# Cross-attention's closing projections: taken by pairs of batches and placed among the last seventeen slots of a three-block kernel

## The chip, the cores and the metric

The kernel runs on one core of a Trainium2 chip. The metric is the device time of one execution in microseconds. Engines are named as in the profile: PE is TensorE (PEld its weight loads), DVE VectorE, ACT ScalarE, POOL GpSimd and SP SyncE, which here only issues DMAs.

## The reference

Three residual blocks follow each other on x, eight batches of 64 rows of 512 features: cross-attention to a context of 1601 rows per batch (16 heads of 64), causal self-attention (16 heads of 32), and a feed-forward block with quantised weights. Only the first block is changed:

```python
xn = _layernorm(x, ln_gamma, ln_beta)
q = (xn @ w_q).reshape(B, SQ, NUM_HEADS, DIM_HEAD)
k, v = jnp.split(context @ w_kv, 2, axis=-1)
scores = jnp.einsum('bqhd,bkhd->bhqk', q * SCALE, k)
attn = jax.nn.softmax(scores, axis=-1)
out = jnp.einsum('bhqk,bkhd->bqhd', attn, v).reshape(B, SQ, INNER)
return (out @ w_out + b_out) * jnp.tanh(gate[0])
```

## The kernel before

The first block never forms keys and values. The prologue absorbs the key weights into the queries; after that the work is cut into 16 units (a batch and half of its 16 heads, 512 columns of head and query) of 13 tiles of 128 context rows (`KT`; the last has 65), 208 tiles in all. Each product is done in three matmuls on high and low parts (`split3`, L96 to L100): high by high, high by low, low by high.

The order of work is written out by **slots**, g = -17 to 207, the same numbering on all engines. In slot g PE computes the scores of tile g+17 (`t_scores`, 12 matmuls), transposes a context tile in units of even number (`t_tr`, L767), and multiplies the probabilities of tile g with the context rows (`t_pv`, 12 matmuls into banks 4 to 7). DVE in slot g subtracts the column maximum from tile g+2 (`v_sub`, L669), makes the low part of the probabilities of tile g+1 (`v_plo`, L676) and of the context rows of tile g+2 (`v_nat`, L682), and takes the running maximum (`v_max`, L664); ACT has the exponential (L615) and the high parts (L622, L629); POOL sums the exponentials (L744) and reduces over partitions (maximum L751, sum L757). Slots 191 to 207 have no scores left, only `t_pv`; slot 191 is where DVE subtracts from tile 193. At a unit's end the weighted sums of the context leave banks 4 to 7 (`out_of_pv`, L642), DVE inverts the 512 sums of keys (`v_invert`, L694) and multiplies the four pieces by them (`v_scale`, L701), and SP stores 1 MB to DRAM as `sums` (L582).

After slot 207 comes the **cross stage**. `cross_sp_early` (slot 192) has loaded the value weights, x, the bias and the gate. The sums come back from DRAM in N = 32 pieces of 128 x 1024, piece n = (j, c) with j a pair of heads and c a chunk of 128 features, all eight batches in one. ACT makes the high part (`piece_high`, L1017), DVE the low part, POOL where c = 3 (`piece_low`, L1040). PE multiplies them with the value weights (192 matmuls of 512 columns), `att_hi` and `att_lo` take the result apart, and 96 more matmuls apply the output weights (`product`), whose own high and low parts are made after the last piece. Between the last products PE transposes the quantised feed-forward weights (`w_group` 0 to 7, L1205; copied out by ACT, L1215). Then DVE adds x and starts the next layer norm. All engines meet at the end of this block of the program; the self-attention block starts there, with DVE at L190. Its projections wait for eight loads issued by POOL (L986, L988), and its first four `w_group`s for `w2q` (L975).

What sets the order is the queue of each engine: the wait of an instruction holds all behind it, on SP too.

```python
            if exists(g + 2):
                v_sub(dve, g + 2)
            if exists(g + 1):
                v_plo(dve, g + 1)
```

## Time and profile before

| | us |
|---|---|
| median of 3 runs | 1542.07 (1537.45 to 1543.13) |
| the profiled execution: its time | 1543.1 |
| its span, first to last instruction | 1541.3 |
| PE busy in it | 1418.6 (92%) |
| DVE busy in it | 1147.3 (74%) |
| ACT, POOL busy in it | 715.2 (46%), 461.2 (30%) |
| mean granted clock of PE | 0.959 of full |

Busy time of PE counts the overlapping ends of matmuls, so what a matmul costs is read from the distance of two starts. "[1.22 <-ACT p_hi L622]" behind a row is the idle time of that engine ahead of the instruction, and who ended it.

### The profile page before, as it was taken

The numbers are of one execution on the slowest core, as the hardware profiler recorded it, in microseconds if no ns is written. First come the engines' busy times: TensorE is split into PE (matmuls) and PEld (weight loads), VectorE is DVE, ScalarE is ACT, GpSimd is POOL, SyncE is SP. The second block draws the span as 40 slices with busy tenths as digits, with TensorE's granted clock in tenths as the row PEclk, the third lists the DMA queues.
The fourth block names the chain that finished last, engine by engine and source line by source line (L and its number), as shares of the span: only waits on it lengthen the run. The fifth ranks groups of instructions, "written<-read, shape, count | busy, mean of one in ns | idle before, by whom it ended". The sixth has DMA issues, their size and how long they took to land. (4 is left out here: it accounts for less than half of the span.)

```text
span 1541.3 us, 19329 instructions
## 1 busy us (share of the span) xinstructions
PE 1418.6 (92%) x6626; PEld 1118.6 (73%) x6626; DVE 1147.3 (74%) x1516; ACT 715.2 (46%) x1252; POOL 461.2 (30%) x352
## 2 busy tenths in 40 slices
PE   6999999999999999999999999999999977687358
PEld 4777888888888888887787778787878755565233
DVE  5455677777777777787778787877887767774976
ACT  4344444445445443544453535343534344644645
POOL 3322232423232233233323232332323233332510
PEclk9999999999999999999999999999999998897658
DMA  6462333343324233433352435243523254793000
GB/s 223 184 243 92 122 110 92 97 142 98 100 96 141 92 106 96 140 94 111 104 158 83 113 100 156 79 121 99 164 69 100 66 173 152 268 243 86 0 1 28
DMA packets 143425, 182.76 MB, mean 119 GB/s; under 512 B 12488, under 2 KB 82632, under 8 KB 143328
## 3 DMA queue, kind: packets, MB, share of 16 engines
q1 hardware_dynamic: 140640, 178.90, 36.7%
q0 software_dynamic: 2688, 2.62, 1.0%
q8 instruction: 54, 0.88, 0.2%
q14 instruction: 43, 0.35, 0.1%
HBM read 147.40 MB, written 36.70 MB: 119 GB/s over the span
## 5 line engine op out<-in xcount | busy, mean ns | idle before, releaser
L744 POOL TENSOR_TENSOR acc<-scores,acc 128x512 f32<-128x512 f32 (+1 forms) x176 | 257.2, 1461 | 620.2 <-ACT scores L615 413.2
L615 ACT ACTIVATE scores<-scores 128x512 f32<-128x512 f32 (+1 forms) x208 | 131.5, 632 | 606.0 <-DVE scores L669 606.0
L676 DVE TENSOR_TENSOR p_lo<-scores,p_hi 128x512 fp32r<-128x512 f32 (+1 forms) x208 | 216.3, 1040 | 252.4 <-ACT p_hi L622 252.4
L98 PE MATMUL psum<-p_hi,nat_hi 128*128 128x512 f32 (+1 forms) x832 | 339.7, 408 | 27.7 <-DVE p_lo L676 26.7
L98 PE MATMUL psum<-aq_hi,ct_hi 128*128 128x512 f32 (+1 forms) x832 | 326.4, 392 | 2.3 <-DVE ct_lo L650 2.3
L100 PE MATMUL psum<-p_hi,nat_lo 128*128 128x512 f32 (+1 forms) x832 | 327.9, 394 | 0.0
L99 PE MATMUL psum<-p_lo,nat_hi 128*128 128x512 f32 (+1 forms) x832 | 326.9, 393 | 0.0
L100 PE MATMUL psum<-aq_hi,ct_lo 128*128 128x512 f32 (+1 forms) x832 | 324.7, 390 | 0.0
L99 PE MATMUL psum<-aq_lo,ct_hi 128*128 128x512 f32 (+1 forms) x832 | 324.5, 390 | 0.0
L98 PEld LDWEIGHTS psum<-p_hi,nat_hi 128*128 128x128 f32 (+1 forms) x832 | 158.1, 190 | 69.3 <-DVE p_lo L676 39.4
L98 PEld LDWEIGHTS psum<-aq_hi,ct_hi 128*128 128x128 f32 (+1 forms) x832 | 152.9, 184 | 42.3 <-DVE ct_lo L650 7.0
L100 PEld LDWEIGHTS psum<-p_hi,nat_lo 128*128 128x128 f32 (+1 forms) x832 | 157.7, 189 | 35.3
L99 PEld LDWEIGHTS psum<-p_lo,nat_hi 128*128 128x128 f32 (+1 forms) x832 | 158.6, 191 | 29.8
L100 PEld LDWEIGHTS psum<-aq_hi,ct_lo 128*128 128x128 f32 (+1 forms) x832 | 152.9, 184 | 36.6
L99 PEld LDWEIGHTS psum<-aq_lo,ct_hi 128*128 128x128 f32 (+1 forms) x832 | 153.0, 184 | 35.8
L682 DVE TENSOR_TENSOR nat_lo<-nat_raw,nat_hi 128x512 fp32r<-128x512 f32 (+1 forms) x208 | 168.5, 810 | 1.6 <-ACT nat_hi L629 1.6
L669 DVE TENSOR_TENSOR scores<-scores,mb 128x512 f32<-128x512 f32 (+1 forms) x208 | 162.3, 780 | 0.0
L664 DVE TENSOR_TENSOR mx<-scores,mx 128x512 f32<-128x512 f32 (+1 forms) x176 | 139.4, 792 | 25.5 <-ACT scores L610 25.5
L610 ACT ACTIVATE scores<-psum 128x512 f32<-128x512 f32 (+1 forms) x208 | 120.6, 580 | 45.8 <-PE psum L100 45.7
L629 ACT ACTIVATE nat_hi<-nat_raw 128x512 fp32r<-128x512 f32 (+1 forms) x208 | 128.1, 616 | 1.0 <-DMA nat_raw<-in_ctx 1.0
L622 ACT ACTIVATE p_hi<-scores 128x512 fp32r<-128x512 f32 (+1 forms) x208 | 128.0, 615 | 0.0
L757 POOL PARTITION_ALL_REDUCE rec<-acc x16 | 53.7, 3358 | 100.2 <-issue 100.2
(199 smaller groups left out, 1534.9 us busy)
## 6 DMA issues: line engine op xcount, KB each, us to landing
nat_raw<-in_ctx SPq DMA_DIRECT2D x192, 256.0 KB
rawt<-in_ctx SPq DMA_DIRECT2D x96, 256.0 KB
aq_raw<-in_L_ffn_w SPq DMA_DIRECT2D x64, 256.0 KB, 3.1
ctx_sums<-ostage SPq DMA_DIRECT2D x16, 1024.0 KB, 5.9
sums_raw<-ctx_sums SPq DMA_DIRECT2D x32, 512.0 KB, 6.8
absorbed_q<-stage SPq DMA_DIRECT2D x32, 448.0 KB, 3.0
aq_raw<-absorbed_q SPq DMA_DIRECT2D x56, 256.0 KB, 3.7
w_quantised<-w_out SPq DMA_DIRECT2D x32, 128.0 KB, 2.9
```

The lines of the kernel that those rows point to most:

```text
L98: mm(out, wh, xh, start=first, stop=False)
L99: mm(out, wh, xl, start=False, stop=False)
L100: return mm(out, wl, xh, start=False, stop=last)
L610: act.activation(scores[0:r, n % SCORES, :], banks[n % 2][0:r, :], ACT.Copy).then_inc(s_out, 1)
L615: act.activation(scores[0:r, n % SCORES, :], scores[0:r, n % SCORES, :], ACT.Exp).then_inc(s_exp, 1)
L622: act.activation(p_hi[0:r, n % PTILES, :], scores[0:r, n % SCORES, :], ACT.Copy).then_inc(s_phi, 1)
L629: act.activation(nat_hi[0:r, n % NATS, :], nat_raw[0:r, n % NATS, :], ACT.Copy).then_inc(s_nhi, 1)
L664: dve.tensor_tensor(mx[0:r, u % 2, :], scores[0:r, n % SCORES, :], before, ALU.max).then_inc(s_mx, 1)
L669: dve.tensor_tensor(scores[0:r, n % SCORES, :], scores[0:r, n % SCORES, :], mb[0:r, u % 2, :], ALU.subtract).then_inc(s_sub, 1)
L676: dve.tensor_tensor(p_lo[0:r, n % PTILES, :], scores[0:r, n % SCORES, :], p_hi[0:r, n % PTILES, :], ALU.subtract).then_inc(s_plo, 1)
L682: dve.tensor_tensor(nat_lo[0:r, n % NATS, :], nat_raw[0:r, n % NATS, :], nat_hi[0:r, n % NATS, :], ALU.subtract).then_inc(s_nlo, 1)
L744: pool.tensor_tensor(acc[0:r, u % 2, :], scores[0:r, n % SCORES, :], before, ALU.add).then_inc(s_sum, 1)
```

## The change

These things change.

- **The cross stage goes by pairs of batches.** The sums come back in Q = 64 pieces q = (t, j, h): t a pair of batches, j a pair of heads, h a half of the feature chunks; a piece is 128 x 2 x 256. The value projection of a group v = q // 2 is 12 matmuls of 256 columns, 384 in all, into banks 0 and 1 by turns; `out_rows` applies the output weights to the 128 rows of t, still 96 matmuls of 512 columns, into banks 2 and 3.
- **Three of four pairs go into slots.** Pieces 0 to 47 are taken three a slot in slots 191 to 206 (`pieces_at`), their low parts one slot earlier; the rows of output follow 4, 3 or 2 slots behind. The last pair (pieces 48 to 63) comes after slot 207, since its batches end there.
- **The scaling moves behind the value projection.** `v_invert` and `v_scale` are gone from every unit; `store_sums` runs at slot 1 of the next unit and not at slot 9. The sums of keys are stored (`store_den`), inverted in compact form in two small steps (`v_compact`), and spread over partitions by 14 DMAs of 64 x 8 x 64 elements (`load_inverse`); the last batch is inverted in place (`v_inverse_last`, 64 x 256 a piece, twice two). `att_scale` multiplies a group by them, two instructions of 64 x 128 out of PSUM, and `att_low` one of 128 x 128.
- **Every fourth low part (q % 4 == 3) is POOL's.**
- **The loads move.** The value weights are loaded at slot 171 and taken apart in slots 179 to 186, x and the bias at slot 177; the output weights at slot 191 and taken apart in slots 194 to 197. The gate is loaded in the prologue, where DVE now waits for three small loads in place of two. `w1q` and `w2q` are loaded after the last piece, and POOL issues the self-attention weights after its last low part.
- `w_group` 0 to 7 stand behind the last values, and the last `out_rows` behind `w_group` 0.
- The ring of score tiles has 18 places, not 19.

```diff
-SCORES = KT + LEAD + 2
+SCORES = KT + LEAD + 1
...
         pool.wait_ge(s_sum, (KT - 1) * (u + 1))
-        if u:
-            pool.wait_ge(s_o, C * u)
+        if u == UNITS - 1:
+            pool.wait_ge(s_rb7, 2)
+        elif u:
+            pool.wait_ge(s_dst, 16 * u)
...
-    by_pool = lambda n: n >= C and n % C == C - 1
...
+    by_pool = lambda q: q % 4 == 3
...
+    def load_sums(sp, q):
+        t, j, h = group_of(q)
+        if q == 0:
+            sp.wait_ge(s_sc, TILES - KT + RAWS)
+            sp.wait_ge(s_st, 16 * 4 * (RT - 1))
+        if t == RT - 1:
+            sp.wait_ge(s_st, 16 * (UNITS - 1 if j < J // 2 else UNITS))
+        if q >= RAWS:
+            sp.wait_ge(s_used, q - RAWS + 1)
+        sp.dma_start(sraw[q % RAWS][:, :, :], sums_cols[j, :, 2 * h:2 * h + 2, 2 * t:2 * t + 2, :].rearrange("p c b n -> p c (b n)")
+                     ).then_inc(s_ld[q % RAWS], 16)
...
+    def load_inverse(sp, t):
...
+        for e in range(2):
+            r = slice(DH * e, DH * (e + 1))
+            for b in range(1 if t == RT - 1 else 2):
+                src = rden_dram.rearrange("b (j e q) -> b e j q", e=2, q=SQ)[2 * t + b, e, :, :]
+                sp.dma_start(rb[t][r, :, b, :], src.unsqueeze(0).to_broadcast([DH, J, SQ])).then_inc(s_rb[t], 16)
...
+    def v_inverse_last(dve, half):
+        dve.wait_ge(s_den, UNITS - 1 + half)
+        dve.wait_ge(s_sc, TILES)
+        for e in range(2):
+            r = slice(DH * e, DH * (e + 1))
+            dve.reciprocal(rb[RT - 1][r, half * (J // 2):(half + 1) * (J // 2), 1, :],
+                           rec[r, :].rearrange("p (j e q) -> p e j q", e=2, q=SQ)[:, e, :, :]).then_inc(s_rb7, 1)
...
+    def load_wo(sp):
         sp.wait_ge(s_sc, TILES)
...
         sp.wait_ge(s_mb, UNITS)
...
+        src = A["L0_xattn_w_out"].rearrange("(i j p) d -> p i j d", i=2, p=P)
+        for i in range(2):
+            sp.dma_start(wo_raw[:, i, :, :], src[:, i, :, :]).then_inc(s_wo[i], 16)
...
+        eng.wait_ge(s_hi_r, q + 1)
+        eng.tensor_tensor(slo[q % RAWS][:, :, :], sraw[q % RAWS][:, :, :], shi[q % RAWS][:, :, :], ALU.subtract).then_inc(s_lo[by_pool(q)], 1)
+    def values(pe, q):
+        t, j, h = group_of(q)
+        v = q // 2
+        if q == 0:
+            pe.wait_ge(s_out, TILES)
+            pe.wait_ge(s_wv_lo, 2 * C)
+        if h == 0 and v >= 2:
+            pe.wait_ge(s_scaled, 2 * (v - 1))
+        wait_low(pe, q)
+        w = slice((j % (J // 2)) * P, (j % (J // 2) + 1) * P)
+        i = 2 * j // J
+        for k in range(2):
+            c = 2 * h + k
+            ins = split3(pe.matmul, banks[v % 2][:, 0:256], wv_hi[i][:, c, w], wv_lo[:, i, c, w],
+                         shi[q % RAWS][:, k, :], slo[q % RAWS][:, k, :], c == 0, c == C - 1)
+        ins.then_inc(s_used, 1)
+    def att_scale(dve, v):
+        t, j = v // J, v % J
+        dve.wait_ge(s_used, 2 * (v + 1))
+        if t < RT - 1:
+            dve.wait_ge(s_rb[t], 16 * 4)
+        else:
+            dve.wait_ge(s_rb[t], 16 * 2)
+            dve.wait_ge(s_rb7, 2 if j < J // 2 else 4)
+        if v >= 4:
+            dve.wait_ge(s_at_lo, v - 3)
+        for e in range(2):
+            r = slice(DH * e, DH * (e + 1))
+            dve.tensor_tensor(tmp[r, v % 4, :].rearrange("p (b q) -> p b q", b=2),
+                              banks[v % 2][r, 0:256].rearrange("p (b e q) -> p e b q", b=2, e=2)[:, e, :, :],
+                              rb[t][r, j, :, :], ALU.mult).then_inc(s_scaled, 1)
+    def att_high(act, v):
+        act.wait_ge(s_scaled, 2 * (v + 1))
+        if v >= ATS:
+            act.wait_ge(s_w, v - ATS + 1)
+        act.activation(at_hi[:, v % ATS, :], tmp[:, v % 4, :], ACT.Copy).then_inc(s_at_hi, 1)
+    def att_low(dve, v):
+        dve.wait_ge(s_at_hi, v + 1)
+        dve.tensor_tensor(at_lo[:, v % ATS, :], tmp[:, v % 4, :], at_hi[:, v % ATS, :], ALU.subtract).then_inc(s_at_lo, 1)
...
+    def out_rows(pe, v):
+        t, j = v // J, v % J
+        if t == 0:
+            pe.wait_ge(s_wo_lo, j + 1)
+        if j == 0 and t >= 2:
+            pe.wait_ge(M["s_x1"], t - 1)
+        if v == 0:
+            pe.wait_ge(s_ct_lo, KT * NB)
+        pe.wait_ge(s_at_lo, v + 1)
+        split3(pe.matmul, banks[2 + t % 2], at_hi[:, v % ATS, :], at_lo[:, v % ATS, :],
+               wo_hi[2 * j // J][:, j % (J // 2), :], wo_lo[:, 2 * j // J, j % (J // 2), :], j == 0, j == J - 1).then_inc(s_w, 1)
...
+    def add_cross(dve, t):
+        dve.wait_ge(s_w, J * (t + 1))
+        if t == 0:
+            dve.wait_ge(s_yb, RT)
+        dve.scalar_tensor_tensor(out=x1[:, t, :], in0=banks[2 + t % 2], scalar=gate[:, 1:2], in1=xr[:, t, :],
+                                 op0=ALU.mult, op1=ALU.add).then_inc(M["s_x1"], 1)
+        dve.wait_ge(M["s_x1"], t + 1)
...
+    def pieces_at(g):
+        i = g - E0
+        return range(PER * i, min(PER * (i + 1), (RT - 1) * GROUP)) if i >= 0 else ()
+    def finished_at(g):
+        return [q // 2 for q in pieces_at(g) if q % 2]
+    def rows_at(g):
+        return [v for v in range((RT - 1) * J) if E0 + max((2 * w + 1) // PER + LAG[w // J] for w in range(v + 1)) == g]
...
+    def cross_pe_slot(pe, g):
+        for q in pieces_at(g):
+            values(pe, q)
...
+    def cross_act_slot(act, g):
+        n = g - (E0 - 12)
...
+        for q in pieces_at(g + 1):
+            piece_high(act, q)
+        for v in finished_at(g - 1):
+            att_high(act, v)
+        for j in (2 * (g - E0 - 3), 2 * (g - E0 - 3) + 1):
+            if 0 <= j < J:
+                wo_high(act, j)
...
+    def cross_dve_early(dve, g):
+        for v in finished_at(g - 1):
...
+            att_scale(dve, v)
...
+    def cross_dve_slot(dve, g):
...
+        for q in pieces_at(g + 1):
+            if not by_pool(q):
+                piece_low(dve, q)
+        for v in finished_at(g - 1):
+            att_low(dve, v)
+        for j in (2 * (g - E0 - 3), 2 * (g - E0 - 3) + 1):
+            if 0 <= j < J:
+                wo_low(dve, j)
+        if g == E0 + 9:
+            v_inverse_last(dve, 0)
+        for t in range(RT - 1):
+            if J * (t + 1) - 1 in rows_at(g - 1):
+                add_cross(dve, t)
...
+        if g == E0 - 2:
+            load_compact(sp, 1)
+            for q in range(RAWS):
+                load_sums(sp, q)
+            load_inverse(sp, 0)
+        if g == E0:
+            load_inverse(sp, 1)
+            load_wo(sp)
+        if g == E0 + 2:
+            store_compact(sp, 1)
+        if g == E0 + 6:
+            load_inverse(sp, RT - 1)
+        if g == E0 + 8:
+            load_inverse(sp, 2)
+        for q in pieces_at(g - 1):
+            load_sums(sp, q + RAWS)
...
+    def cross_sp_end(sp):
+        store_sums(sp, UNITS - 1)
+        for q in range(FIRST_LATE + RAWS, Q):
+            load_sums(sp, q)
+        sp.wait_ge(s_pv, TILES)
+        sp.wait_ge(s_sum, (KT - 1) * UNITS)
         sp.dma_start(M["w1q"][:, :, :], dram["w1q"].rearrange("c p d -> p c d")).then_inc(M["s_wq_in"][0], 16)
...
+    def cross_dve_end(dve):
         out_of_pv(dve, UNITS - 1, 1)
...
+        for v in finished_at(TILES - 1):
+            att_scale(dve, v)
+            att_low(dve, v)
+        for v in range(LAST, RT * J):
+            for q in (2 * v, 2 * v + 1):
+                if not by_pool(q):
+                    piece_low(dve, q)
+            if v == LAST + 2:
+                add_cross(dve, RT - 2)
+            if v == LAST + J // 2 + 1:
+                v_inverse_last(dve, 1)
+            if v > LAST:
+                att_scale(dve, v - 1)
+                att_low(dve, v - 1)
+        att_scale(dve, RT * J - 1)
+        att_low(dve, RT * J - 1)
+        add_cross(dve, RT - 1)
...
+    def cross_pe_end(pe):
+        for g in range(TILES, TILES + LAG[0] + 1):
+            for v in rows_at(g):
+                out_rows(pe, v)
+        for v in range(LAST, RT * J):
+            for q in (2 * v, 2 * v + 1):
+                values(pe, q)
+            if v > LAST:
+                out_rows(pe, v - 1)
+        for s in s_raw:
+            pe.wait_ge(s, 2 * UNITS)
+        for n in range(HC // 2):
+            w_group(pe, M, banks, n)
+            if n == 0:
+                out_rows(pe, RT * J - 1)
```

SyncE's queue around slot 191. Before, in slot 192 (`nat_raw` is a context tile, `ctx_sums` the stored sums):

```order
L555 DMA nat_raw<-in_ctx 128x512
L947 DMA wv_raw<-in_L_xattn_w_kv 128x4x1024
L949 DMA rawt<-in_x 128x4x512
L951 DMA b_out<-in_L_xattn_b_out 128x512
L952 DMA gate<-in_L_xattn_gate 128x1
L555 DMA nat_raw<-in_ctx 128x512 x10
```

and with the change, slots 191 to 193 (`inverse_119` is the inverse of pair 1, `wo_raw` the output weights):

```order
L560 DMA nat_raw<-in_ctx 128x512
L989 DMA inverse_119<-inverse_sums 64x8x64 x4
L1017 DMA wo_raw<-in_L_xattn_w_out 128x4x512 x2
L560 DMA nat_raw<-in_ctx 128x512
L954 DMA sums_raw_106<-ctx_sums 128x2x256
L954 DMA sums_raw_107<-ctx_sums 128x2x256
L954 DMA sums_raw_108<-ctx_sums 128x2x256
```

The first pieces that slot 193 multiplies, 6 to 8, are now queued behind the output weights.

VectorE's queue in one of the last slots, before (two slots):

```order
L669 TENSOR_TENSOR scores<-scores,mb 128x512
L676 TENSOR_TENSOR p_lo<-scores,p_hi 128x512
L682 TENSOR_TENSOR nat_lo<-nat_raw,nat_hi 128x512
L669 TENSOR_TENSOR scores<-scores,mb 128x512
L676 TENSOR_TENSOR p_lo<-scores,p_hi 128x512
L682 TENSOR_TENSOR nat_lo<-nat_raw,nat_hi 128x512
```

and with the change (slot 197, one slot):

```order
L675 TENSOR_TENSOR scores<-scores,mb 128x512
L1085 TENSOR_TENSOR att_scaled<-psum,inverse_118 64x128 x2
L1085 TENSOR_TENSOR att_scaled<-psum,inverse_119 64x128 x2
L682 TENSOR_TENSOR p_lo<-scores,p_hi 128x512
L688 TENSOR_TENSOR nat_lo<-nat_raw,nat_hi 128x512
L1054 TENSOR_TENSOR sums_lo_115<-sums_raw_109,sums_hi_103 128x512
L1054 TENSOR_TENSOR sums_lo_116<-sums_raw_110,sums_hi_104 128x512
L1097 TENSOR_TENSOR at_lo<-att_scaled,at_hi 128x128 x2
L1037 TENSOR_TENSOR wo_lo<-wo_raw,wo_hi_128 128x512 x2
```

`att_scale` stands between the subtraction and `v_plo`, all else behind the low part of the context rows.

## Rows read from the trace of the kernel before

**Rows 1.** Busy time by stretch (from:to, busy of each engine, granted clock, DMA share, GB/s).

```profile
170.00:1170.00 1000.00, 992.86 (x4525) 805.44 (x4524) 780.98 (x1008) 458.17 (x862) 302.59 (x186) 1.00 0.37 111
...
1229.00:1301.00 72.00, 51.67 (x182) 38.00 (x182) 53.01 (x62) 30.56 (x52) 25.80 (x16) 0.88 0.41 131
...
1321.00:1372.00 51.00, 44.67 (x180) 34.43 (x180) 44.65 (x37) 33.46 (x39) 23.84 (x13) 0.96 0.89 314
```

**Rows 2.** Timeline of TensorE, a slot in the middle (start, us, engine, line, operation).

```profile
300.54 0.39 PE L98 MATMUL psum<-aq_hi,ct_hi 128*128 128x512 f32 x1
...
305.98 0.39 PE L98 MATMUL psum<-aq_hi,ct_hi 128*128 128x512 f32 x1
```

**Rows 3.** TensorE slots with transposes; then the weight loads, grouped by form.

```profile
183.72 0.60 PE L767 MATMUL psum<-ident,rawt 128*128 128x128 f32 x4
...
189.63 0.60 PE L767 MATMUL psum<-ident,rawt 128*128 128x128 f32 x4
...
L99 PEld LDWEIGHTS psum<-p_lo,nat_hi 128*128 128x128 f32 x768 | 146.5, 191 | 27.5
```

**Rows 4.** Timeline of VectorE in the last 17 slots, and one of its groups there.

```profile
1231.04 0.68 DVE L669 TENSOR_TENSOR scores<-scores,mb 128x512 f32<-128x512 f32 x1
1232.93 0.69 DVE L676 TENSOR_TENSOR p_lo<-scores,p_hi 128x512 fp32r<-128x512 f32 x1 [1.22 <-ACT p_hi L622]
1233.54 0.68 DVE L682 TENSOR_TENSOR nat_lo<-nat_raw,nat_hi 128x512 fp32r<-128x512 f32 x1
1234.14 1.53 DVE L669 TENSOR_TENSOR scores<-scores,mb 65x512 f32<-65x512 f32 x1
...
1279.27 1.74 DVE L694 RECIPROCAL rec<-rec 128x256 f32<-128x256 f32 x1
...
1294.97 1.34 DVE L676 TENSOR_TENSOR p_lo<-scores,p_hi 128x512 fp32r<-128x512 f32 x1 [1.22 <-ACT p_hi L622]
...
1300.61 0.68 DVE L676 TENSOR_TENSOR p_lo<-scores,p_hi 65x512 fp32r<-65x512 f32 x1
...
L998 DVE TENSOR_TENSOR wv_lo<-wv_raw,wv_hi 128x1024 fp32r<-128x1024 f32 x4 | 6.6, 1650 | 0.3 <-ACT wv_hi L994 0.3
```

**Rows 5.** GpSimd, the SyncE queue and ScalarE around the loads of the stage's weights.

```profile
1233.91 1.98 POOL L751 PARTITION_ALL_REDUCE mb<-mx  x1 [5.76 <-issue]
...
1234.63 0.85 SPq L947 DMA_DIRECT2D wv_raw<-in_L_xattn_w_kv  x1
...
1248.34 0.63 ACT L629 ACTIVATE nat_hi<-nat_raw 128x512 fp32r<-128x512 f32 x1 [0.95 <-DMA nat_raw<-in_ctx]
```

**Rows 6.** DMA issues from 1200 us on: count, KB each, median us to landing.

```profile
ctx_sums<-ostage SPq DMA_DIRECT2D x3, 1024.0 KB, 5.8
wv_raw<-in_L_xattn_w_kv SPq DMA_DIRECT2D x1, 2048.0 KB, 8.9
...
w1q<-w_quantised SPq DMA_DIRECT2D x1, 2048.0 KB, 21.8
...
sb<-in_L_attn_bo POOLq DMA_DIRECT2D x1, 128.0 KB, 22.1
```

**Rows 7.** VectorE, ScalarE and TensorE after the last slot.

```profile
1306.53 1.29 DVE L642 COPY ostage<-psum 128x512 f32<-128x512 f32 x2 [1.35 <-PE psum L100]
...
1354.91 1.41 DVE L1047 TENSOR_TENSOR at_lo<-psum,at_hi 64x512 fp32r<-64x512 f32 x2
...
1408.99 0.38 DVE L190 BATCH_NORM_AGGREGATE mv<-stats 128x2 f32<-128x6 f32 x4 [0.55 <-PEq L1123]
...
1398.17 5.61 ACT L1215 ACTIVATE w1t<-psum 128x1024 bf16<-128x1024 bf16 x6 [3.89 <-PE psum L1205]
...
1417.60 7.67 PE L1499 MATMUL psum<-sw,ht 128*128 128x512 bf16 x28 [0.56 <-ACT ht L1405]
```

**Rows 8.** Waits of TensorE in slots 0 to 190, longest first.

```profile
PE psum L98 <- DVE p_lo L676: 5.9, 10, 0.9
```

**Rows 9.** TensorE after a pause, in the last slots.

```profile
1277.71 0.80 PE L98 MATMUL psum<-p_hi,nat_hi 128*128 128x512 f32 x1 [3.69 <-DVE p_lo L676]
```

More of the change, by code:

```diff
@@ L921, in attention @@
-    (M["w1q"], M["w1t"]), _ = mem.run(mem.offset["sums_raw0"], (("w1q", [P, HC, D], BF16), ("w1t", [P, C, HID], BF16)))
+    E0 = TILES - AHEAD
+    RAWS = 6
+    ATS = 8
+    GROUP = 2 * J
+    Q = RT * GROUP
+    PER = 3
+    base, spare = mem.offset["ct_hi"], mem.next
+    KIB = 1024
+    at_base = lambda kib: base + kib * KIB
+    shi = [mem.put(f"sums_hi{i}", [P, 2, 256], F32R, at=at_base(2 * i)) for i in range(RAWS)]
+    sraw = [mem.put(f"sums_raw{i}", [P, 2, 256], F32, at=at_base(26 + 2 * i)) for i in range(RAWS)]
@@ L1607, in ffn @@
         ("both_scales", [P, 2], F32)))
-    assert end <= mem.offset["sb"]
+    assert end <= mem.offset["w1q"]
     s_sp, s_mt = sem("max_spread"), sem("spread_transposed")
```

406 lines of the change are left out of this document (176 added, 230 removed).

## The prediction

> **What bounds the kernel now.** I read four views, in this order: the busy times by stretch, TensorE's timeline, VectorE's timeline of the last slots, and the queues with their loads. The reader should see three regimes.
>
> In the slots with scores TensorE is the bound: 993 of 1000 us busy at the full clock, VectorE at 781 [rows 1]. A slot is 24 matmuls of 512 columns in 5.44 us, 0.227 us each [rows 2]. From slot 191 on only 12 matmuls (2.72 us) are left, and VectorE sets the pace: subtract, low part, low part, with 1.22 us of idling in the middle where it waits for ACT, 3.1 us in all [rows 4]. From 1231.0 to 1301.3 these 16 intervals take 70.3 us, TensorE busy for 51.7 of 72 [rows 1, 4]. Then comes the cross stage, to 1409.0 [rows 7], held up by low parts on VectorE and GpSimd and by the loads (DMA share 0.89, [rows 1]). So the last slots have room on TensorE, and none on VectorE beyond the 1.22 us.
>
> **Slots 0 to 190.** `v_scale` and `v_invert` leave VectorE. It isn't the bound here; what TensorE waits for `p_lo` is 5.9 us in 10 places [rows 8]. Against that, slots 177 to 186 gain the value weights' high and low parts, and the prologue waits for one more small load. I take 0 for the slots (between -5.9 and +4) and +0.5 for the prologue.
>
> **Slots 191 to 206.** TensorE adds 18 matmuls of 256 columns and 1.5 groups of output (4.5 matmuls of 512, 1.02 us). The trace has no matmul of 256 columns with this operand type. The nearest rows: a slot with four 128-column transposes is 5.91 us against 5.44, so 0.12 each [rows 2, 3], and 0.227 for 512 columns. Between these ends I take 0.125, half of the 512-column price plus a little: a slot becomes 2.72 + 18 x 0.125 + 1.02 = 6.0.
>
> The Trainium skill ("TensorE: Matmul & The Clock Gate", Part 3, "The mechanism") speaks against this: a weight load overlaps matmuls in flight only where its row group differs. All of these use every row, so load and matmul would add up. By the weight load's 0.191 us [rows 3] a 512-column matmul could then not start every 0.227 us, as it does [rows 2]; I go by the rows, and the other outcome is rival B.
>
> VectorE: of the 70.3 us some 14 are extras that the change moves: 6.6 for four low parts of the value weights, two inversions of 1.74 [rows 4], one pair of copies and two pairs of scaled pieces at 1.3 a pair (as the copies, [rows 7]). The other 56 / 16 = 3.5 is what a slot costs with its hand-overs. A low part of a piece is 128x512, whose pitch is 0.60 to 0.61 [rows 4]. Two a slot are VectorE's, but GpSimd's third costs it the same: a low part beside a GpSimd operation took 1.34 in place of 0.69 [rows 4]. So 3 x 0.6 = 1.8, and `att_low` 1.5 x 0.3 = 0.45. `att_scale` (64x128 out of PSUM, between 0.17, a quarter of 128x512, and the 0.70 of a 64x512, [rows 7]; I take 0.3) stands ahead of `p_lo` and lies in the 1.22 us gap. Sum 5.8. TensorE and VectorE come out nearly level; slot 6.0, sixteen of them 96.0.
>
> The skill ("SBUF — State Buffer", "Who interferes with whom") says that a VectorE instruction with two SBUF inputs contends with a GpSimd one that reads SBUF; the 1.34 agrees. Were GpSimd's pieces free, VectorE would save 16 x 0.6, about 10 us, which the level TensorE would mostly not let through.
>
> Extras on VectorE in this stretch: eight `wo_low` at 0.6 (4.8), two inversions in place (3.4, by the 1.74 of [rows 4]), two `add_cross` (2 x 2 x 0.7 = 2.8), copies of unit 14 (1.3): 12.3 in all.
>
> **The queue.** SP issues the first pieces at slot 189, then at slot 191 the output weights, 2 MB, which wait for the last maximum: the all-reduce ends at 1235.9 and `wv_raw`, which waits for the same now, is issued at 1234.6 [rows 5]. 2 MB take 8.9 us [rows 6], and everything SP has behind them (pieces 6 to 8) is held: they land at about 1248, wanted at 1240. That is +8, once, between 0 (if they are in ahead) and +12. The trace has a small one of this kind: ACT waits 0.95 for `nat_raw` at 1247.4, behind `wv_raw` [rows 5].
>
> So the slots end at 1231.0 + 0.7 (three low parts in slot 190 less two scalings) + 96.0 + 12.3 + 8.0 = 1348.0, and unit 15's copies start 5.2 us later, as before (1301.3 to 1306.5, [rows 4, 7]): 1353.2.
>
> **Last quarter.** Pieces 48 to 55 need only unit 14 and can start at once; from 56 on they need unit 15's store, 5.8 us [rows 6], covered by the first four groups. A group costs VectorE 2 x 0.6 + 2 x 0.3 + 0.3 = 2.1 and TensorE 12 x 0.125 + 0.68 = 2.2; nothing now fills the gaps of the chain load, high, low, product, scale, so I take 2.8 (2.2 to 3.5). `w1q` follows `load_sums(63)`, which waits for piece 57, five groups: copies 1.3 + 14.0 + `add_cross` 1.4 = 16.7, at 1370. It needs between 8.9 (`wv_raw`) and 21.8 us (as `w1q` now, with `w2q` and more around it, [rows 6]); I take 11, so 1381. Behind it eight `w_group`s of 0.94, as ACT's copies now [rows 7], and 0.9 to finish: 8.4. The last output is done by 1384 (three more groups from 1370). The block ends at about 1389.5, where it ended at 1409.0: -19.5.
>
> **Behind it.** GpSimd issues the self-attention loads only after piece 63, at about 1381; they took 22.1 us to land [rows 6], so 1403. The first projections stand 8.6 us behind the block's end (1409.0 to 1417.6, [rows 7]), then 1398: +5, between 0 and +9.
>
> **Sum.** -19.5 + 5 + 0.5 = -14.0. The profiled execution took 1543.1, 1.0 over the median, which makes 1529 either way within a microsecond. The likeliest case has its own range, 1520 to 1540 (queue 0 to 12, group 2.2 to 3.5, tail 0 to 9).
>
> **Rivals.**
> - **C, no queue stall and weights in time.** The stall of 8 needs the pieces wanted within 9 us of slot 191, and three are consumed a slot; if the slots are slower at first, it vanishes, and if the loads at the end take 17 us like less crowded ones, the 5 goes too: 1529 - 13 = 1516. For it: six loaded pieces are two slots' worth (12 us). Against: the ring has exactly these six. 0.22.
> - **B, matmuls of 256 columns cost nearly like 512.** A slot is then 2.72 + 18 x 0.227 + 1.02 = 7.8, +1.8 each. VectorE's extras partly fit in that room, so 16 x 1.8 - 12.3 - 4 = +12.5; the last quarter 8 x 0.6 = +4.8: 1546. For it: twice as many weight loads, each 0.191 in the rows [rows 3], against 0.125. Against: the transposes, with a load each, cost 0.12. 0.16. By the skill's rule of Part 3 it would be this case or worse.
> - **D, slower: the clock falls in the slots.** In the last slots now TensorE pauses for 3.69 us and its matmul then takes 0.80, twice the 0.39, at 1.2 GHz [rows 2, 9]; the granted clock of that stretch is 0.88 [rows 1]. If the new slots still have such pauses (waits for scaled groups, banks 0 and 1 by turns), a slot at 1.2 GHz takes 6.0 + 5.1 = 11.1. From three such slots on the gain of 14 is gone, and from five the kernel is over 0.5% slower; with six or seven 1560 to 1565. For it: four hand-overs between engines in each slot where there were two. Against: a TensorE busy for the whole slot had 1.00 in slots 0 to 190. 0.12.
>
> **How the numbers follow.** Forecast 0.50, C 0.22, B 0.16, D 0.12. Half a percent, about what a measurement of this kernel can tell from no change, is 7.7 us: bounds 1534.4 and 1549.8. The forecast's range lies to three quarters under 1534 and reaches 1540; C is faster altogether; B is half same, half slower, with a small part faster; D is mostly slower. Faster 0.60, same 0.24, slower 0.16. The range from 1508 (C with its bounds) to 1552 leaves out D and the far end of B.
>
> **What would show it.** In the profile after: the slots' 24 matmuls unchanged at 5.44; slots 191 to 206 at about 6.0 with TensorE over 0.9 busy and clock above 0.95 (D: below 0.8); 256-column matmuls every 0.125 (B: 0.2 or more); one wait of 5 to 10 us of ACT or DVE for a piece near 1240 (C: none); unit 15's copies near 1353; `w1q` landing near 1381 as what TensorE waits for; the block's end near 1390; the first projection waiting for its weights until about 1403. The forecast is wrong if the first slots with pieces take over 7 us without a load being late, or if slots 0 to 190 have changed in length.

## The result, and the profile after

The changed kernel takes 1533.8 us (median of 10 runs, 1532.4 to 1536.5) against 1541.0 for the kernel before on the same chip (10 runs, 1537.5 to 1543.1): a ratio of 0.9953, 95% interval 0.9943 to 0.9964. The forecast was 1529 us in 1508 to 1552. The two profiled executions stand 10.3 us apart (spans 1541.3 and 1531.0), and the medians 7.2: that of before took 1543.1, 2.1 over its median, and that of the changed kernel 1532.65, 1.1 under. The stretches below are those of the profiled executions.

First the busy times by stretch of the changed kernel (columns as in [rows 1]).

```profile
170.00:1170.00 1000.00, 1000.00 (x4581) 817.66 (x4580) 715.30 (x945) 474.31 (x876) 302.77 (x190) 1.00 0.38 116
1229.00:1250.00 21.00, 12.37 (x60) 11.18 (x61) 13.07 (x20) 8.58 (x17) 8.03 (x5) 0.67 0.69 228
1250.00:1270.00 20.00, 10.71 (x52) 9.29 (x51) 13.87 (x26) 8.55 (x19) 6.55 (x6) 0.74 0.33 100
1270.00:1301.00 31.00, 28.13 (x158) 23.96 (x156) 24.91 (x43) 16.74 (x35) 9.35 (x7) 1.00 0.69 199
```

In the first row the reader is to see the number of matmuls, not the busy time: 4581 in the 1000 us for which [rows 1] have 4525. The 56 more are 12.7 us of work at 0.227. In the second and third, 41 us in the middle of the new slots, TensorE is busy a little over half of the time and its granted clock falls to 0.67 and 0.74; in the fourth it is as the prediction had it, busy and at full clock.

The waits of TensorE from 1225 to 1365 us in the changed kernel (who waited <- for whom: total, times, longest):

```profile
PE psum L98 <- POOL sums_lo L1054: 26.0, 3, 11.1
PE psum L98 <- DVE att_scaled L1085: 4.8, 3, 1.8
PE psum L98 <- DVE sums_lo L1054: 0.4, 1, 0.4
```

Nearly all of it is three waits for a low part on GpSimd: pieces 3, 11 and 51. GpSimd's timeline around the first and the third of them shows what stands ahead:

```profile
1223.69 2.02 POOL L745 PARTITION_ALL_REDUCE mb<-mx  x1 [6.31 <-issue]
1235.10 1.25 POOL L738 TENSOR_TENSOR acc<-scores,acc 128x512 f32<-128x512 f32 x1 [9.39 <-issue]
1236.32 1.26 POOL L1054 TENSOR_TENSOR sums_lo<-sums_raw,sums_hi 128x512 fp32r<-128x512 f32 x1
...
1348.69 3.25 POOL L753 PARTITION_ALL_REDUCE rec<-acc  x1 [5.97 <-issue]
1359.14 1.25 POOL L1054 TENSOR_TENSOR sums_lo<-sums_raw,sums_hi 128x512 fp32r<-128x512 f32 x1 [7.21 <-issue]
```

An all-reduce of 2 us has 6.3 us of idling ahead of it and 9.4 behind it, with no other engine named as the releaser: for 18 us (1217.4 to 1235.1) GpSimd does nothing else. What stands in its queue there are two `MODIFY_POOL_CONFIG` ahead of the all-reduce (1217.6) and two behind it, ahead of the next ordinary instruction (1225.7); the idling follows each pair. The kernel before has the same pattern, and shows it in rows that the prediction did not read (the configuring instructions of its sixteen maxima, then its timeline):

```profile
L751 POOLq MODIFY_POOL_CONFIG  x32: 2/11/20, 109.9 to 1228.4; - x32
...
1188.33 3.66 POOL L757 PARTITION_ALL_REDUCE rec<-acc  x1 [5.78 <-issue]
1199.17 6.77 POOL L744 TENSOR_TENSOR acc<-scores,acc 128x512 f32<-128x512 f32 x4 [7.18 <-issue]
```

From 170 to 1228 us no wait of TensorE there is put down to GpSimd. Last, the end of the program's block in the changed kernel: the copies of unit 15, the issue of w1q, the last load that GpSimd issues, its median time to landing, ScalarE's last copies of w1q, and the first instruction of the next block on VectorE.

```profile
1350.04 1.29 DVE L648 COPY ostage<-psum 128x512 f32<-128x512 f32 x2 [2.85 <-PE psum L100]
...
1370.90 0.42 SPq L1222 DMA_DIRECT2D w1q<-w_quantised  x1
...
1385.63 0.60 POOL L1234 DMA_DIRECT2D sb<-in_L_attn_bo  x1
...
sb<-in_L_attn_bo POOLq DMA_DIRECT2D x1, 128.0 KB, 13.8
...
1384.88 6.52 ACT L1378 ACTIVATE w1t<-psum 128x1024 bf16<-128x1024 bf16 x7 [0.61 <-PE psum L1368]
...
1400.11 0.38 DVE L193 BATCH_NORM_AGGREGATE mv<-stats 128x2 f32<-128x6 f32 x4 [14.21 <-PEq L1288]
```

The work ends at 1391.4; the load lands at 1385.6 + 13.8 = 1399.4, and 0.7 us later the next block starts.

Four landmarks cut the profiles into stages. They are the starts of the last maximum's all-reduce on GpSimd (about slot 190), of the copies of unit 15 on VectorE (behind slot 207), of the issue of w1q, and of the first instruction of the next block on VectorE.

| us | last maximum | copies of unit 15 | w1q issued | next block |
|---|---|---|---|---|
| before | 1233.9 | 1306.5 | 1369.4 | 1409.0 |
| predicted | about 1234.4 | 1353.2 | 1370 | 1389.5, weights at 1403 |
| changed | 1223.7 | 1350.0 | 1370.9 | 1400.1 |

From the last maximum to the next block the kernel before takes 175.1 us and the changed kernel 176.4. **In these executions the new cross stage won nothing. The 10 us were won before it,** in slots for which the prediction had put down 0. VectorE's first instruction of slot 191, the subtraction from tile 193, says the same, 1231.04 before [rows 4] and in the changed kernel:

```profile
1220.86 0.68 DVE L675 TENSOR_TENSOR scores<-scores,mb 128x512 f32<-128x512 f32 x1
```

A landmark also carries what the prologue took: the first of the sixteen all-reduces for a maximum stands at 121.2 us before and 121.3 in the changed kernel, but anywhere from 120.4 to 123.0 in the runs below. So between runs it is stretches that are compared, and not the landmarks alone.

### The profile page after: what moved, and what is told of

It reads as the page before. It is cut to its first block and busy times, and to the rows that moved or that the text cites. A ratio compares the mean times of both kernels' runs of the same rounds, so it can differ in the third digit from the quotient of the medians.

```text
span 1531.0 us, 19935 instructions
## 1 busy us (share of the span) xinstructions
PE 1414.3 (92%) x6818; PEld 1134.5 (74%) x6818; DVE 1076.0 (70%) x1533; ACT 724.5 (47%) x1304; POOL 457.8 (30%) x361
## 3 DMA queue, kind: packets, MB, share of 16 engines
q0 software_dynamic: 2688, 2.62, 1.1%
## 5 line engine op out<-in xcount | busy, mean ns | idle before, releaser
L738 POOL TENSOR_TENSOR acc<-scores,acc 128x512 f32<-128x512 f32 (+1 forms) x176 | 254.1, 1444 | 609.1 <-ACT scores L621 401.1
L682 DVE TENSOR_TENSOR p_lo<-scores,p_hi 128x512 fp32r<-128x512 f32 (+1 forms) x208 | 226.8, 1090 | 240.3 <-ACT p_hi L628 240.1
L98 PE MATMUL psum<-p_hi,nat_hi 128*128 128x512 f32 (+1 forms) x832 | 335.5, 403 | 3.0 <-DVE p_lo L682 2.9
L616 ACT ACTIVATE scores<-psum 128x512 f32<-128x512 f32 (+1 forms) x208 | 122.0, 587 | 121.7 <-PE psum L100 121.3
L688 DVE TENSOR_TENSOR nat_lo<-nat_raw,nat_hi 128x512 fp32r<-128x512 f32 (+1 forms) x208 | 156.5, 752 | 8.5 <-ACT nat_hi L635 8.5
L675 DVE TENSOR_TENSOR scores<-scores,mb 128x512 f32<-128x512 f32 (+1 forms) x208 | 158.3, 761 | 0.0
```

The lines of the kernel that those rows point to most:

```text
L98: mm(out, wh, xh, start=first, stop=False)
L616: act.activation(scores[0:r, n % SCORES, :], banks[n % 2][0:r, :], ACT.Copy).then_inc(s_out, 1)
L675: dve.tensor_tensor(scores[0:r, n % SCORES, :], scores[0:r, n % SCORES, :], mb[0:r, u % 2, :], ALU.subtract).then_inc(s_sub, 1)
L682: dve.tensor_tensor(p_lo[0:r, n % PTILES, :], scores[0:r, n % SCORES, :], p_hi[0:r, n % PTILES, :], ALU.subtract).then_inc(s_plo, 1)
L688: dve.tensor_tensor(nat_lo[0:r, n % NATS, :], nat_raw[0:r, n % NATS, :], nat_hi[0:r, n % NATS, :], ALU.subtract).then_inc(s_nlo, 1)
L738: pool.tensor_tensor(acc[0:r, u % 2, :], scores[0:r, n % SCORES, :], before, ALU.add).then_inc(s_sum, 1)
```

## The experiments

Two questions: where the 10 us ahead of the last maximum came from, and what the cross stage lost. The theories were called V (VectorE's scaling made TensorE's low parts late), G (pieces on GpSimd stand behind its all-reduces), Q (the 2 MB of output weights stand ahead of pieces 6 to 8 in the queue) and E (the block's end waits for GpSimd's loads). In the tables the landmarks are as above; the ratio is to the kernel before on the same chip.

### The scaling alone

The kernel before, with the inversion and the scaling of units 0 to 14 cut to one column. All instructions and semaphores stay; the kernel leaves out the division by the sums of keys there, and what it returns is not the result:

```diff
+        if u < UNITS - 1:
+            cols = slice(HALF // 2 * i, HALF // 2 * i + 1)
         dve.reciprocal(rec[:, cols], rec[:, cols]).then_inc(s_rec, 1)
...
-        dve.tensor_tensor(ostage[:, c, :], ostage[:, c, :], rec[:, :], ALU.mult).then_inc(s_o, 1)
+        w = slice(0, HALF if u == UNITS - 1 else 1)
+        dve.tensor_tensor(ostage[:, c, w], ostage[:, c, w], rec[:, w], ALU.mult).then_inc(s_o, 1)
```

> The kernel before, with the inversion and the scaling of units 0 to 14 cut to one column each; the division by the sums of keys is left out there. Theory V (what the change gained in slots 0 to 190 is VectorE's own scaling and inverting, which made low parts late for TensorE): the last maximum's all-reduce comes about 10 us earlier (1224 in place of 1233.9), as in the changed kernel, and the last slots lose 3 to 6 us more: 1525 to 1532, where the kernel before has 1541. Rival (the gain came from somewhere else in the change: the ring of 18, later stores, the loads' new places): the all-reduce stays at 1232 to 1234 and the time within 6 us of 1541, by the last slots alone.

| | last maximum | copies | w1q | next block | median | ratio |
|---|---|---|---|---|---|---|
| scaling cut | 1215.8 | 1284.8 | 1348.7 | 1387.8 | 1520.2 | 0.9872 (0.9857 to 0.9887) |

The gain is larger than theory V had it: 18.1 us up to the last maximum (0.7 of it already there at the first all-reduce, 120.5 against 121.2), 3.6 more in the last slots, 20 in the median. V stands, with its size nearly doubled. Its last maximum, and its row of TensorE between 170 and 1170 us, which explains what the prediction had missed:

```profile
1215.79 1.80 POOL L754 PARTITION_ALL_REDUCE mb<-mx  x1 [5.91 <-issue]
...
170.00:1170.00 1000.00, 1000.00 (x4582) 817.25 (x4581) 718.05 (x1021) 474.22 (x874) 306.64 (x190) 1.00 0.37 112
```

The busy time of a matmul of 512 columns is shown as 0.39 us, though the next one can start 0.227 behind it. So up to 0.16 us of every wait lies inside the modelled end and shows as no wait. Counted from start to start instead, the intervals of over 0.30 us between 660 and 1180 us add up to 15.2 us beyond 0.227 each in the kernel before, and to 4.0 in the changed kernel: 11.2 us, where the view of waits showed 5.9 for `p_lo` [rows 8]. The other part of the 18.1 is made behind 1180 us, for the most part on VectorE: TensorE's last scores start 13.4 us earlier than in the kernel before (1210.9 and 1224.3), VectorE's subtraction of slot 191 18.3 (1212.7 and 1231.0). The Trainium skill ("Perfetto Trace Analysis", "Tensor Engine Instruction (MATMUL, LD_WEIGHTS)") says that the end of a matmul in the profile is estimated and not measured; these rows agree, and put 0.16 us a matmul on it.

Beside this run the changed kernel is 7.9 us later at the last maximum (1223.7 against 1215.8), 7.1 without the prologue's difference of 0.8. The starts show 3.4 us of it as four late low parts in slots 183 to 186, the rows of TensorE there being

```profile
1185.09 0.50 PE L98 MATMUL psum<-p_hi,nat_hi 128*128 128x512 f32 x1 [0.33 <-DVE p_lo L682]
...
1192.03 0.50 PE L98 MATMUL psum<-p_hi,nat_hi 128*128 128x512 f32 x1 [1.21 <-DVE p_lo L682]
...
1198.96 0.51 PE L98 MATMUL psum<-p_hi,nat_hi 128*128 128x512 f32 x1 [1.20 <-DVE p_lo L682]
```

(the fourth is inside the modelled end). In those slots VectorE makes the low parts of the value weights and adds the bias to x while it also quantises feed-forward weights. Most of the rest is VectorE's lag behind TensorE: from TensorE's last scores to the subtraction of slot 191 it is 5.2 us in the changed kernel (1215.7 to 1220.9) and 1.8 with the scaling cut (1210.9 to 1212.7). That these additions are the cause is likely but not shown; the run that moved them (below) changed nothing.

### Three pieces off GpSimd, and all of them

```diff
-    by_pool = lambda q: q % 4 == 3
+    by_pool = lambda q: q % 4 == 3 and q not in (3, 11, 51)
```

> Pieces 3, 11 and 51 go from GpSimd to VectorE; the other nine of GpSimd's pieces stay. Theory G (GpSimd's all-reduces hold the pieces behind them): in the changed kernel TensorE waits 11.1, 9.3 and 5.6 us for these three pieces, and each stands on GpSimd behind an all-reduce with some 7 to 9 us of its own idle time after it. Then all three waits shrink, the first to what the loads leave (3 to 6 us), the others to under 2: unit 15's copies 8 to 14 us earlier, and the time 8 to 14 us under the changed kernel's 1533.8, less what three low parts cost VectorE (about 2). Theory Q (the 2 MB of output weights ahead of pieces 6 to 8 in the queue, and VectorE's extras): the waits stay, only with VectorE as the one waited for, and the time is within 2 us of 1533.8.

And all of them:

```diff
-    by_pool = lambda q: q % 4 == 3
+    by_pool = lambda q: False
```

> All 64 low parts on VectorE, none on GpSimd. By the prediction's reading (GpSimd's low part costs VectorE as much as its own) the steady slots stay at about 6.4 us, and with no all-reduce ahead of any piece the three waits fall as in the run with three pieces moved: 8 to 14 us under 1533.8. If instead GpSimd's low parts are free for VectorE, VectorE does 12 more at 0.6 us in the slots and 4 in the last quarter: the time is 5 to 8 us above that of the run with three pieces moved.

| | last maximum | copies | w1q | next block | median | ratio |
|---|---|---|---|---|---|---|
| three moved | 1222.3 | 1342.3 | 1358.4 | 1387.7 | 1523.7 | 0.9887 (0.9871 to 0.9903) |
| all on VectorE | 1223.9 | 1340.0 | 1371.0 | 1393.2 | 1527.2 | 0.9910 (0.9896 to 0.9925) |

Three instructions of 0.7 us moved from one engine to another give 10.1 us, inside what G expected; Q alone expected nothing. But the first wait did not shrink to 3 to 6 us. TensorE's longest waits from 1225 to 1360 us, three moved:

```profile
PE psum L98 <- DVE att_scaled L1085: 16.9, 5, 8.7
PE psum L98 <- POOL sums_lo L1054: 1.5, 3, 0.8
```

8.7 us stay, and ScalarE's row shows for what (three moved):

```profile
1234.45 2.12 ACT L1050 ACTIVATE sums_hi<-sums_raw 128x512 fp32r<-128x512 f32 x3 [7.04 <-DMA sums_raw<-ctx_sums]
```

So this wait had two causes side by side, each enough for most of it: GpSimd behind its all-reduce, and pieces 6 to 8 behind the 2 MB.

With all low parts on VectorE the stretch from the last maximum to the copies falls from 126.3 to 116.1 us, 3.9 better than with three moved (120.0). In the slots, then, the low parts that stayed on GpSimd cost more than they took off VectorE, and the expected loss of 5 to 8 us did not come there. The run is slower in total for another reason: with no piece to wait for, GpSimd issues its loads at 1340, in the middle of the last pieces, and from the copies to w1q it takes 30.9 us where the run with three moved takes 16.1. Unit 15's store, for which pieces 56 to 63 wait, then needs 21.7 us to land (6.3 in the changed kernel).

### The queue

`load_wo` behind the piece loads of slot 192 in place of ahead of those of slot 191:

```diff
         if g == E0:
             load_inverse(sp, 1)
-            load_wo(sp)
...
         for q in pieces_at(g - 1):
             load_sums(sp, q + RAWS)
+        if g == E0 + 1:
+            load_wo(sp)
```

> The output weights are issued after the piece loads of slot 192, not ahead of those of slot 191. Theory Q: pieces 6 to 8 land some 6 us earlier, and TensorE's wait of 11.1 us near 1226 falls to about 5; the time falls by 4 to 7 us. Theory G: GpSimd is not able to make its low part before about 1235 whatever has landed, so that wait stays at 9 to 11 us and the time within 2 us of 1533.8; it may rise by 1 to 3 us if the output weights are now late at slot 194.

Alone it does nothing: 1533.9 us, ratio 0.9954 (0.9935 to 0.9972), from the last maximum to the copies 126.6 us (126.3 without it), and TensorE still waits 26.7 us for GpSimd:

```profile
PE psum L98 <- POOL sums_lo L1054: 26.7, 3, 12.7
```

Then the same once GpSimd is out of the way. First only pieces 55, 59 and 63 on GpSimd:

```diff
-    by_pool = lambda q: q % 4 == 3
+    by_pool = lambda q: q in (55, 59, 63)
```

> GpSimd keeps only pieces 55, 59 and 63; all of those in slots are VectorE's. If GpSimd's low parts in slots are worth nothing (the all-VectorE run reached unit 15's copies at 1340.0, the run with three pieces moved at 1342.3), the copies come at 1340 to 1341, and, since GpSimd issues its loads late again and not in the middle of the last pieces, the last quarter is as in the run with three pieces moved (16 us from the copies to w1q): about 1521 to 1522. Otherwise it is at 1524 or over.

and this together with the diff above, the output weights late:

> As the kernel with pieces 55, 59 and 63 on GpSimd, and the output weights issued after the piece loads of slot 192. Theory G and Q together: the wait near 1228 has two causes side by side, GpSimd behind its all-reduce and the queue behind 2 MB; with the first gone, the second is what is left of it (8.7 us in the run with three pieces moved). Then this order is now worth 4 to 7 us, where it was worth nothing alone: about 1516. Rival (the output weights are then late for slot 194, or only shift the wait): within 2 us of the kernel without it.

| | last maximum | copies | w1q | next block | median | ratio |
|---|---|---|---|---|---|---|
| 55, 59, 63 | 1223.8 | 1340.1 | 1356.8 | 1386.5 | 1519.8 | 0.9871 (0.9856 to 0.9885) |
| and late output weights | 1224.7 | 1339.7 | 1355.1 | 1384.8 | 1516.0 | 0.9848 (0.9832 to 0.9863) |

The first came out as expected, and a little below (1519.8 for 1521 to 1522). It joins the faster slots of one run (116.3 us from the last maximum to the copies) to the undisturbed last quarter of the other (16.7). The second gives 3.8 us in the medians, under the 4 to 7 expected, and only 2.6 us from the last maximum to the next block in the profiled executions (162.7 and 160.1 us), 1.3 of it up to the copies. TensorE's waits from 1225 to 1360 us have lost the long one:

```profile
PE psum L98 <- DVE att_scaled L1085: 11.6, 8, 2.9
PE psum L98 <- DVE sums_lo L1054: 2.5, 2, 2.1
```

VectorE subtracts from tile 195 at 1233.1 (1240.0 with the weights early), from the next at 1243.2 (1245.4) and from the one behind at 1252.9 (1253.8): most of the 6.9 us won is given back within two slots. The first of them is the same queue again: the output weights are now issued at 1227.0, the next three pieces (9 to 11) behind them at 1231.5, and ScalarE waits 4.1 us for those until 1239.6, VectorE for ScalarE:

```profile
1240.26 2.58 DVE L1054 TENSOR_TENSOR sums_lo<-sums_raw,sums_hi 128x512 fp32r<-128x512 f32 x3 [3.89 <-ACT sums_hi L1050]
```

So the late issue shortened the wait and moved it from pieces 6 to 8 to pieces 9 to 11, as the expectation's rival had it in part. In the second of them VectorE is busy nearly throughout, with three low parts of 1.3 us each, the output weights' low parts and unit 14's copies. Q is a cause of the first wait, but what this edit is worth lies between 1 and 4 us, and these runs say it no better; a place for the 2 MB where no piece queues behind them was not tried.

### The end of the block

GpSimd's eight loads ahead of its last four low parts:

```diff
     def cross_pool_end(pool):
-        for q in range(FIRST_LATE, Q):
-            if by_pool(q):
-                piece_low(pool, q)
         pool.wait_ge(s_pv, TILES)
...
+        for q in range(FIRST_LATE, Q):
+            if by_pool(q):
+                piece_low(pool, q)
```

> GpSimd issues the eight loads of the self-attention block before its last four low parts, not after them. Theory E (the end of the program's block waits for those loads to land, at 1399.4 in the changed kernel, while the last work is done at 1391.4): the block ends 6 to 9 us earlier, near 1392, and the time falls by as much, less up to 4 us if piece 51's low part is delayed by the issuing. Rival (the block's end has a fixed cost of that size, or waits for w2q): the idle stretch ahead of the block's end stays at 9 to 12 us for TensorE and the time changes by less than 2 us, or rises by the delay.

| | copies | w1q | ACT done | GpSimd's last load landed | next block | median |
|---|---|---|---|---|---|---|
| changed | 1350.0 | 1370.9 | 1391.4 | 1399.4 | 1400.1 | 1533.8 |
| loads early | 1349.9 | 1377.7 | 1398.6 | 1374.1 | 1398.9 | 1534.9 |
| 55, 59, 63 and late weights | 1339.7 | 1355.1 | 1375.6 | 1383.8 | 1384.8 | 1516.0 |

(landed is issue plus time to landing.) E holds in its mechanism: whichever comes last, the work or the load, the block ends 0.3 to 1.0 us behind it. At the block's end each engine has a `DRAIN`, and GpSimd's shows the wait itself. In the changed kernel (duration in ns, start):

```profile
L1288 POOLq DRAIN  x1: 17026/17026/17026, 1382.8 to 1382.8; - x1
L1288 ACTq DRAIN  x1: 2907/2907/2907, 1388.5 to 1388.5; - x1
```

GpSimd's ends at 1399.8, when its last load has landed, all others by 1391.4; with the loads early GpSimd's ends at 1388.9 and ScalarE's last, at 1398.6. The rival with a fixed cost is out, since it falls from 8.7 us behind the work to 0.3. So is a wait for w2q, which lands 13.8 us ahead of the next block in the changed kernel (1371.4 + 14.9 = 1386.3). But nothing was gained, because piece 51's low part now stands behind the eight loads in GpSimd's queue. They follow the all-reduce at once, without its second idle time; that comes behind them. GpSimd has issued them by 1357.0, its two `MODIFY_POOL_CONFIG` stand there, and it idles for 10.1 us:

```profile
1367.10 1.25 POOL L1054 TENSOR_TENSOR sums_lo<-sums_raw,sums_hi 128x512 fp32r<-128x512 f32 x1 [10.14 <-issue]
```

That low part came at 1359.1 in the changed kernel; TensorE's wait for it grows from 5.6 to 13.7 us, and w1q is issued 6.8 us later.

Two more edits went for this end, both on the kernel with pieces 55, 59 and 63 and late output weights. One leaves piece 63 to VectorE, so that GpSimd issues earlier:

```diff
-    by_pool = lambda q: q in (55, 59, 63)
+    by_pool = lambda q: q in (55, 59)
```

> As the kernel with the late output weights, but GpSimd makes only pieces 55 and 59, and so issues the self-attention loads one piece's wait earlier, about 3 us. If the end of the block waits for these loads alone, the time falls by 2 to 3 us more; if w1q and w2q, ahead of them in the same 16 engines, set when they land, by under 1 us.

It issued its last load at 1362.6 in place of 1369.9, and this took 23.0 us to land in place of 13.9: 1385.6, and 1517.6 us (ratio 0.9849, 0.9834 to 0.9863). So the time to landing is not a fixed one; it grew by what the issue came earlier. The other issues w1q right behind unit 15's store:

```diff
         store_sums(sp, UNITS - 1)
-        for q in range(FIRST_LATE + RAWS, Q):
-            load_sums(sp, q)
         sp.wait_ge(s_pv, TILES)
...
         sp.dma_start(M["w1q"][:, :, :], dram["w1q"].rearrange("c p d -> p c d")).then_inc(M["s_wq_in"][0], 16)
+        for q in range(FIRST_LATE + RAWS, Q):
+            load_sums(sp, q)
```

> The kernel of the run e9_late_wo with w1q issued as soon as unit 15's sums are stored, ahead of the loads of pieces 54 to 63. In e9_late_wo the work ends at 1375.6, the block's end comes at 1384.8, one microsecond behind the last of GpSimd's loads, and 6.5 MB (w1q, w2q, those loads) begin only at 1355. If the 16 DMA engines' volume sets when GpSimd's loads land, 2 MB less behind 1355 bring them 5 to 8 us earlier and the time down by 3 to 6 us, less up to 3 for pieces 54 to 57 that come late. If the loads' own latency sets it (14 us whatever is ahead of them), nothing is gained: within 2 us of 1516, or over it by the delay of the pieces.

1523.0 us, ratio 0.9886 (0.9870 to 0.9901), worse by 7 in the medians and by 6 going by the ratios: nothing gained, and the delay of the pieces was about twice what was expected of it. ScalarE waits for piece 54, behind 2 MB:

```profile
1355.90 1.39 ACT L1050 ACTIVATE sums_hi<-sums_raw 128x512 fp32r<-128x512 f32 x2 [6.52 <-DMA sums_raw<-ctx_sums]
```

and since GpSimd's loads wait for the last pieces, they moved back with them (last issue 1377.2).

What is left of the end looks like the volume; no run shows it apart. The kernel of the late output weights, by stretch:

```profile
1339.00:1355.00 16.00, 13.82 (x83) 11.30 (x82) 12.26 (x26) 8.45 (x18) 1.28 (x1) 1.00 0.67 198
1355.00:1370.00 15.00, 11.52 (x87) 8.56 (x86) 10.59 (x20) 5.44 (x12) 7.40 (x10) 1.00 1.01 333
1370.00:1385.00 15.00, 2.03 (x31) 1.59 (x29) 0.21 (x4) 5.76 (x8) 0.70 (x3) 0.70 0.96 158
```

From w1q's issue to the block's end the DMA engines are full (1.01 and 0.96), and TensorE and VectorE idle behind 1370.

### The value weights elsewhere, and everything together

On the kernel with pieces 55, 59 and 63 and late output weights:

```diff
+    def wv_at(g):
+        n = g - (E0 - 12)
+        return [n] if 0 <= n < C else [n - 3] if C + 3 <= n < 2 * C + 3 else []
...
-        if 0 <= g - (E0 - 10) < RT:
-            bias_x(dve, g - (E0 - 10))
+        if 0 <= g - (E0 - 12) < RT:
+            bias_x(dve, g - (E0 - 12))
```

> The kernel of e9_late_wo with the value weights' parts 4 to 7 made in slots 186 to 189, not 183 to 186, and the bias added in slots 179 to 182, not 181 to 184. Theory W: in slots 183 to 186 VectorE also quantises four pieces of feed-forward weights, and the four waits of TensorE there (3.5 us in the changed kernel) come from the sum; with the additions moved to slots in which VectorE has about 1 us to spare, they go: the last maximum 3 to 5 us earlier than 1224.7, and the time down by 2 to 4 us. Rival: the room is not there, or VectorE's backlog at slot 190 hits the first pieces instead: within 1 us of e9_late_wo.

1517.3 us, ratio 0.9849 (0.9831 to 0.9867), as without it: the gain of 2 to 4 us expected is not there, and the rival named with it (the room is not there) holds. The last maximum does come 1.4 us earlier (1223.3), but so does the prologue, by 2.2 (first all-reduce 120.8 and 123.0). From the first all-reduce to the last it is 1102.5 us, 1101.7 without the move; counted by starts, the late low parts of these slots cost TensorE 2.1 us, 2.5 without the move. From the last maximum to the next block it is 160.7 and 160.1.

Then this, w1q's early issue and only pieces 55 and 59 on GpSimd, all in one kernel:

> Both of the edits above, and GpSimd makes only pieces 55 and 59, so that it issues its loads earlier. If the three are independent: 1516 less 3 to 6, less 2 to 4, less about 2: 1504 to 1511. If the earlier GpSimd loads again only crowd w1q and w2q (as in the run with pieces 55 and 59 alone, which was no faster): the sum of the other two, 1507 to 1512.

1519.8 us, ratio 0.9863 (0.9846 to 0.9880). The parts did not add up, most likely because w1q's early issue costs here too.

The best of these is the changed kernel with only pieces 55, 59 and 63 on GpSimd and the output weights issued one slot later: 1516.0 us, ratio 0.9848, against 0.9953 for the change as it was made. The variant with the value weights moved can't be told from it.

## Why the prediction was right or wrong, point by point

The direction and the range held: faster by 0.5% where 0.8% was forecast. But the sum came this close by errors that cancel, and that is luck. Up to the last maximum the profile is 10.7 us ahead of the forecast; from there to unit 15's copies it loses 7.5 us, to w1q's issue 4.2, and to the next block 9.7, of which 5 were forecast a little later.

- **Slots 0 to 190: 0 forecast, -10.2 measured.** This is the step that failed in kind. It took the 5.9 us of [rows 8] for all that low parts cost TensorE and held the new work against it. With scaling and inverting cut alone the last maximum comes 18.1 us earlier, and the changed kernel is 7.9 behind that. The prediction had named a change of length in these slots as a sign that it is wrong, and so it was here. Even its own lower bound, -5.9, was too narrow, since that view hides the part of a wait that lies inside a matmul's modelled end.
- **A matmul of 256 columns: 0.125 forecast, 0.12 measured.** TensorE, a steady slot of the changed kernel:

```profile
1293.07 0.28 PE L98 MATMUL psum<-sums_hi,wv_hi 128*128 128x256 f32 x1
1293.19 0.28 PE L99 MATMUL psum<-sums_lo,wv_hi 128*128 128x256 f32 x1
```

  Rival B is out. So is the rule of the Trainium skill ("TensorE: Matmul & The Clock Gate", Part 3, "The mechanism") that a weight load overlaps matmuls in flight only where its row group differs: all of these use every row, their weight loads take 0.19 us each, and the matmuls still start every 0.12.
- **The slot: 6.0 forecast.** With all low parts on VectorE, three subtractions in a row stand at 1313.3, 1319.3 and 1325.1, 5.9 us each. With GpSimd's share (1323.3, 1329.8, 1336.1) it is 6.4. The reading that GpSimd's low parts save VectorE nothing was right; they even cost. The stretch as a whole was put too low: without its stall the forecast is 110.8 us from the last maximum to the copies, and the best run, which has no wait of over 2.9 us on TensorE, takes 115.0. And the first slots with pieces took 9 to 13 us at times (VectorE's subtractions at 1246.3, 1255.7, 1268.5), in part with no load late, which the prediction had named as its other sign of being wrong.
- **The stall: 8 us forecast, once.** Measured: 11.1 and 9.3 in slots and 5.6 in the last quarter, 26 in all. The queue in front of pieces 6 to 8 was real, 8.7 of the first wait's 11.1 us being left with GpSimd out of the way; but beside it, and alone in the two other waits, stood GpSimd's all-reduces, which were in no term. The text named the queues that the loads are moved past, SP's, but not what GpSimd's pieces are queued behind. From the last maximum to the copies it forecast 118.8 us and 126.3 came.
- **Last quarter: 16.7 forecast, 20.9 measured** from the copies to w1q, the difference being for the most part piece 51's wait; 15.4 to 16.7 in the runs without it. So the 2.8 us a group were right. w1q landed in 10.2 us (11 forecast).
- **Behind it: +5 forecast, +8.7 measured, by another mechanism.** GpSimd's late loads were the right suspect, and 1399.4 is near the 1403 forecast. But it isn't the first projection that waits for them, it is the end of the block, so the whole delay counts and not what is left of it 8.6 us later. In the kernel before they landed at 1395.0 (issued at 1372.9, 22.1 us), 13 us before the end of the work.
- **Rival C** (no queue stall, weights in time, 1516) did not come in the change; the best experiment reaches just that number, but not as C had it: with a wait for pieces left, with the weights still late, and with 10 us won in slots where C has none. **Rival D** came in part: the granted clock was 0.67 and 0.74 for 41 us around the two stalls, 1.00 from 1270 to 1301 us with TensorE busy again, and 0.86 and 0.84 in two later stretches (1301 to 1325, and 1348 to 1370 with piece 51's wait). It followed the waits and did not sustain itself.

## What to carry to other kernels

Price what an engine is relieved of by a run in which this work is cut out, or count the starts: a view of waits with modelled ends shows a matmul-bound engine as busy while it loses some per cent. Before giving work to an engine because it is idle, look at what idles it: GpSimd was at 30%, but its idle time lay around its all-reduces, and an instruction queued there is up to 18 us late. And when two causes stand side by side, undoing one of them alone can show nothing; the other must be gone first.
